# Expert stage of a mixture of experts: two interleaved chains of blocks become one chain, with the next expert's weights gathered slab by slab

### Which function is being tuned?

```python
rprobs = softmax(h @ gate_w.T)                 # 8 experts
topw, topi = top_k(rprobs, 2)
topw = topw / sum(topw)
for e in range(8):                             # FFN = 2048
    w1, w3 = w13[e, :FFN], w13[e, FFN:]
    g = silu(h @ w1.T) * (h @ w3.T)
    out = out + (g @ w2[e].T) * wfull[:, e:e + 1]
```

### Which lines change?

The blocks run in the order of the experts, in one chain. SBUF holds two sets again, in one tensor of twice the width: the upper half is what TensorE reads, the lower half receives the next expert. While an expert's blocks run, block i of it gathers slab i of the next expert, and its last block gathers all slabs that remain. After each step VectorE copies a slab (8192 and 4096 columns in two instructions) to the upper half, for every block: from the lower half if the next block begins an expert, else from the upper half onto itself. The place is read into a register once per block. w1, w3 and w2 of a slab lie together in DRAM and are one gather. The router computes further index tables.

```diff
-                        t.wait_ge(*w13_ld[p][c](k + 1))
+                        if m == 0:
+                            t.wait_ge(*w_first[c](1))
+                        else:
+                            t.wait_ge(*cp13(4 * (m - 1) + c + 1))
...
                     if s2 >= 0:
...
-                        t.wait_ge(*w2_ld[p][c](k + 1))
+                        if m > 0:
+                            t.wait_ge(*cp2(4 * (m - 1) + c + 1))
```

GpSimd:

```diff
+                def slab(place, c, index, sig):
                     g.indirect_dma_start(
+                        out=ws[:, place + c * SLABC:place + (c + 1) * SLABC], out_offset=None, in_=Z["wsl"][c],
+                        in_offset=bass.IndirectOffsetOnAxis(ap=index, axis=0),
+                        bounds_check=last_w, oob_is_err=False).then_inc(sig.h, 16)
+
+                def next_slab(m, c):
+                    if m < NBLK - 1:
+                        if m > 0:
+                            g.wait_ge(*cp13(4 * (m - 1) + c + 1))
+                            g.wait_ge(*cp2(4 * (m - 1) + c + 1))
+                        slab(0, c, Rt.widx(c, m), w_ld[c])
...
                 for m in range(NBLK):
-                    again13(m, 0)
-                    again2(m - 1, 2)
-                    again13(m, 1)
-                    again2(m - 1, 3)
+                    next_slab(m, 0)
+                    next_slab(m, 1)
                     if m > 0:
                         add_rows(m - 1)
-                    again13(m, 2)
-                    again2(m, 0)
+                    next_slab(m, 2)
                     if m + NID < NBLK:
                         ids(m + NID)
-                    again13(m, 3)
-                    again2(m, 1)
+                    next_slab(m, 3)
                     if m + 2 < NBLK:
                         rows(m + 2)
```

VectorE:

```diff
+                def copy_slab(q, lo, n, sig):
+                    o = (q % 4) * SLABC + lo
+                    v.tensor_copy(out=ws[:, WSPAN + o:WSPAN + o + n],
+                                  in_=ws[:, o:o + WSPAN + n][:, bass.ds(at[q // 4 + 1], n)]).then_inc(sig.h, 1)
...
+                    if s % 4 == 0 and s // 4 + 1 < NBLK:
+                        at[s // 4 + 1] = v.value_load(Rt.place_of(s // 4 + 1), min_val=0, max_val=WSPAN)
+                    q = s - 2
+                    if 0 <= q < NS - 4:
+                        v.wait_ge(*w_ld[q % 4](q // 4 + 1))
+                        copy_slab(q, 0, W13C, cp13)
+                    q = s - 3
+                    if 0 <= q < NS - 4:
+                        v.wait_ge(*o_mm(q + 1))
+                        copy_slab(q, W13C, W2C, cp2)
```

More of the change, by code:

```diff
@@ L4 @@
 import concourse.mybir as mybir
+import concourse.bacc as bacc
 from concourse.bass_utils import run_bass_kernel_spmd
@@ L48, in __init__ @@
         self.made = 0
+        self.at = {}
         first = (nc.sbuf_base + 31) // 32 * 32
@@ L67, in end, with sb @@
         sig.pool.insert(0, (sig.h, sig.base + n * sig.step))
-    def sb(self, es, name, shape, dt, high=False):
+    def sb(self, es, name, shape, dt, high=False, room=False):
         size = 1
@@ L81, in sb @@
         es.callback(self.give_back, at, at + size)
+        self.at[name] = at
+        if room:
+            return None
         return self.nc.alloc_sbuf_tensor_at(name, shape, dt, offset=at)
@@ L1021, with xidx, xidxs, place @@
 SLABC = W13C + W2C
+WSPAN = 4 * SLABC
 BIG = 65536.0
[L1023 to L1044, removed]
+NID = 4
+RW, RK = 6, 5
 class Route:
     def __init__(self, K, es):
[L1050 to L1056, removed]
+        self.all = K.sb(es, "R_all", [128, 256], I32, high=True)
+        self.wts = K.nc.alloc_sbuf_tensor_at("R_wts", [128, 2 * RW], F32, offset=K.at["R_all"])
+        self.o = 2 * RW
+    def xidx(self, j):
+        return self.all[:, self.o + j:self.o + j + 1]
+    def xidxs(self):
+        return self.all[:, self.o:self.o + NBLK]
+    def place(self):
+        return self.all[:, self.o + NBLK:self.o + 2 * NBLK]
+    def place_of(self, m):
+        return self.all[0:1, self.o + NBLK + m:self.o + NBLK + m + 1]
+    def widx(self, c, m):
+        o = self.o + 2 * NBLK + c * (NBLK - 1) + m
+        return self.all[:, o:o + 1]
+    def widxs(self, c):
+        o = self.o + 2 * NBLK + c * (NBLK - 1)
+        return self.all[:, o:o + NBLK - 1]
+    def first(self):
+        return self.all[:, 250:251]
+    def pair(self, m):
+        return self.wts[:, 2 * (m % RW):2 * (m % RW) + 2]
+    def tok(self, m):
+        return self.all[:, 251 + m % RK:252 + m % RK]
+def stage_wo_route(K, src, wo, w_ready, W, Z, Rt, ws, ws_ld, shift):
     nc = K.nc
@@ L1072, in stage_wo_route @@
         one_b = K.sb(es, "W_ones", [128, 128], BF16)
-        cst = K.sb(es, "W_cst", [128, 1344], F32)
+        cst = K.sb(es, "W_cst", [128, 1408], F32)
         pri, ereg = cst[:, 0:GE], cst[:, 32:32 + GE]
@@ L1093, in stage_wo_route @@
         big, hit = [K.sb(es, f"W_big{i}", [128, NBLK * NEXP], F32) for i in range(2)]
-        ej, bj, chg, fx, fy = [K.sb(es, f"W_v{i}", [128, NBLK], F32) for i in range(5)]
+        ej, bj, nj, lj, fx = [K.sb(es, f"W_v{i}", [128, NBLK], F32) for i in range(5)]
+        some, nx = [K.sb(es, f"W_e{i}", [128, NEXP], F32) for i in range(2)]
+        last_e = K.sb(es, "W_last", [128, 1], F32)
+        later = cst[:, 1344:1408]
         py = [K.ps(es, f"W_py{i}", [128, D]) for i in range(2)]
@@ L1118, in _ @@
                 for c in range(4):
-                    g.dma_start(out=ws[:, c * SLABC:c * SLABC + W13C], in_=Z["w13"][c][0:128, :]
-                                ).then_inc(ws_ld.h, 16)
-                    g.dma_start(out=ws[:, c * SLABC + W13C:(c + 1) * SLABC], in_=Z["w2"][c][0:128, :]
+                    g.dma_start(out=ws[:, WSPAN + c * SLABC:WSPAN + (c + 1) * SLABC], in_=Z["wsl"][c][0:128, :]
                                 ).then_inc(ws_ld.h, 16)
@@ L1306, in _ @@
                 ever = lambda x: x.rearrange("p (o e) -> p o e", o=1).broadcast_to((128, NBLK, NEXP))
+                evn = lambda x: x.rearrange("p (o e) -> p o e", o=1).broadcast_to((128, NEXP, NEXP))
+                nxt(v.tensor_scalar(out=some[:], in0=nb[:], scalar1=0.0, scalar2=None, op0=ALU.is_gt))
+                nxt(v.tensor_tensor(out=nx[:], in0=ke[:, 0:NEXP], in1=some[:], op=ALU.mult))
+                nxt(v.tensor_reduce(out=last_e[:], in_=nx[:], axis=AX.X, op=ALU.max))
+                nxt(v.scalar_tensor_tensor(out=nx[:], in0=some[:], scalar=-99.0, in1=nx[:], op0=ALU.mult, op1=ALU.add))
@@ L1307, in _ @@
+                nxt(v.tensor_tensor(out=te(big[:, 0:64]), in0=te(later), in1=evn(nx[:]), op=ALU.add))
+                nxt(v.tensor_reduce(out=nx[:], in_=te(big[:, 0:64]), axis=AX.X, op=ALU.min))
                 nxt(v.tensor_tensor(out=te(big[:]), in0=te(kj), in1=ever(inc[:]), op=ALU.is_ge))
                 nxt(v.tensor_reduce(out=ej[:], in_=te(big[:]), axis=AX.X, op=ALU.add))
-                nxt(v.tensor_scalar(out=ej[:], in0=ej[:], scalar1=float(NEXP - 1), scalar2=None, op0=ALU.min))
+                nxt(v.tensor_scalar(out=ej[:], in0=ej[:], scalar1=last_e[:], scalar2=None, op0=ALU.min))
@@ L1316, in _ @@
[L1316 to L1321, removed]
@@ L1322, in _ @@
-                nxt(v.tensor_copy(out=Rt.widx[:], in_=fy[:]))
+                for by_expert, by_block in ((base, bj), (nx, nj), (nb, lj)):
+                    nxt(v.tensor_tensor(out=te(big[:]), in0=te(hit[:]), in1=ever(by_expert[:]), op=ALU.mult))
+                    nxt(v.tensor_reduce(out=by_block[:], in_=te(big[:]), axis=AX.X, op=ALU.add))
+                nxt(v.tensor_tensor(out=bj[:], in0=j128, in1=bj[:], op=ALU.subtract))
+                nxt(v.tensor_scalar(out=fx[:], in0=bj[:], scalar1=pcol, scalar2=None, op0=ALU.add))
@@ new lines, in _ @@
+                nxt(v.scalar_tensor_tensor(out=fx[:], in0=ej[:], scalar=float(T), in1=fx[:], op0=ALU.mult, op1=ALU.add))
+                nxt(v.tensor_copy(out=Rt.xidxs(), in_=fx[:]))
+                nxt(v.tensor_scalar(out=fx[:, 0:1], in0=ej[:, 0:1], scalar1=0.0, scalar2=BIG,
+                                    op0=ALU.is_equal, op1=ALU.mult))
+                nxt(v.scalar_tensor_tensor(out=fx[:, 0:1], in0=ej[:, 0:1], scalar=128.0, in1=fx[:, 0:1],
+                                           op0=ALU.mult, op1=ALU.add))
@@ new lines, in _ @@
+                nxt(v.tensor_scalar(out=fx[:, 0:1], in0=fx[:, 0:1], scalar1=pcol, scalar2=None, op0=ALU.add))
+                nxt(v.tensor_copy(out=Rt.first(), in_=fx[:, 0:1]))
+                nxt(v.tensor_scalar(out=nj[:], in0=nj[:], scalar1=128.0, scalar2=pcol, op0=ALU.mult, op1=ALU.add))
+                nxt(v.tensor_scalar(out=bj[:], in0=bj[:], scalar1=1.0 / 128, scalar2=None, op0=ALU.mult))
+                nxt(v.tensor_scalar(out=lj[:], in0=lj[:], scalar1=-1.0, scalar2=None, op0=ALU.add))
@@ new lines, in _ @@
+                for c in range(4):
+                    nxt(v.scalar_tensor_tensor(out=fx[:], in0=lj[:], scalar=float(c), in1=bj[:], op0=ALU.min,
```

(105 more changed lines are left out.)

14 lines of the change are left out of this document (removed).

### Where does the old version spend its time?

One profiled execution on the slowest core, in us unless ns is written; L12 is line 12 of the kernel. 1 busy time (PEld: TensorE's weight loads), 2 busy tenths in 40 slices (PEclk: granted clock), 3 DMA queues, 4 the chain that ended last, 5 costly groups with the idle time before them and its releaser, 6 DMA issues. The chain is left out here.

```text
span 4031.6 us, 41947 instructions; the slowest of 8 cores (3950.1 to 4031.6 us)
## 1 busy us (share of the span) xinstructions
PE 2655.0 (66%) x13472; PEld 1142.5 (28%) x13472; DVE 1314.2 (33%) x1939; ACT 1338.1 (33%) x1852; POOL 723.9 (18%) x637
## 2 busy tenths in 40 slices
PE   5999737899625329669489977302242424499999
PEld 2333213333112114234144433100010101233443
DVE  3344436455312201112012111476535345300111
ACT  3677625677512102112012211331332333322221
POOL 0000001333100514235245533000211110000000
PEclk9999968999867669889799988656676768699999
DMA  6100154100296494963942557520000003460111
GB/s 142 38 23 23 33 142 161 33 23 28 53 192 111 64 187 67 174 117 56 197 78 35 89 97 147 177 86 8 8 16 8 16 8 120 117 144 32 42 42 37
DMA packets 107937, 319.88 MB, mean 79 GB/s; under 512 B 51710, under 2 KB 52350, under 8 KB 96448
## 3 DMA queue, kind: packets, MB, share of 16 engines
q0 software_dynamic: 64000, 183.11, 25.3%
q1 hardware_dynamic: 43728, 134.07, 10.9%
HBM read 1176.96 MB, written 76.21 MB: 311 GB/s over the span
## 5 line engine op out<-in xcount | busy, mean ns | idle before, releaser
L1989 PE MATMUL C_pmm<-C_xk,C_wk 128*128 128x512 bf16 x256 | 76.9, 473 | 438.1 <-DMA C_wk<-c_wkT 438.1
L1514 PE MATMUL M_ps<-B_wsx,M_xT 128*128 128x512 bf16 x1280 | 298.8, 387 | 80.6 <-DMA B_wsx<-b_w,R_widx 77.2
L1582 DVE TENSOR_TENSOR M_gb<-M_sil,M_ps 128x512 bf16<-128x512 f32 x156 | 107.3, 688 | 695.4 <-PE M_ptg L1525 497.1
L1550 ACT ACTIVATE M_sil<-M_ps 128x512 f32<-128x512 f32 x156 | 93.2, 597 | 655.3 <-PE M_ps L1514 490.2
L391 ACT ACTIVATE B_E<-B_S 128x1024 bf16<-128x1024 f32 (+1 forms) x320 | 275.7, 898 | 79.1 <-PE B_S L349 74.4
L391 ACT ACTIVATE A_E<-A_S 128x1024 bf16<-128x1024 f32 (+1 forms) x320 | 277.0, 897 | 75.0 <-PE A_S L349 71.4
L1514 PE MATMUL M_ps<-B_wsy,M_xT 128*128 128x512 bf16 x1216 | 275.1, 379 | 0.0
L1840 PE MATMUL D_psi<-D_U,D_wi 128*128 128x512 bf16 x1024 | 245.1, 382 | 18.8 <-DMA D_wi<-d_wiT 18.8
L1856 PE MATMUL D_pso<-D_wo,D_inter 128*128 128x512 bf16 x1024 | 221.7, 379 | 0.0
L1556 ACT ACTIVATE M_gT<-M_ptg 128x512 bf16<-128x512 bf16 x156 | 93.1, 597 | 319.5 <-PE M_ptg L1525 315.8
L1514 PEld LDWEIGHTS M_ps<-B_wsx,M_xT 128*128 128x128 bf16 x1280 | 127.2, 100 | 240.2 <-issue 97.2
(11 more groups left out here) (296 smaller groups left out, 4359.5 us busy)
## 6 DMA issues: line engine op xcount, KB each, us to landing
xm<-J_x SPq DMA_DIRECT2D x48, 512.0 KB, 3.0
J_x<-xm SPq DMA_DIRECT2D x32, 512.0 KB, 5.3
H_x<-xin SPq DMA_DIRECT2D x16, 512.0 KB, 3.7
A_rb<-z_rcps SPq DMA_DIRECT2D x32, 256.0 KB, 3.8
J_x<-xin SPq DMA_DIRECT2D x16, 512.0 KB, 5.2
z_r<-J_ru SPq DMA_DIRECT2D x16, 512.0 KB, 2.7
B_rb<-z_rcps SPq DMA_DIRECT2D x32, 256.0 KB, 3.8
W_r<-z_r SPq DMA_DIRECT2D x16, 512.0 KB, 14.6
```

The costliest lines, as they stand in the source:

```text
L1514: mm = t.matmul(ps[s % 2][:], xT[:, dt * 128:(dt + 1) * 128], ws[p][:, o:o + CH], start=(dt == 0), stop=(dt == NDT - 1))
L1550: s.activation(out=sil[:], in_=ps1[k % 2][:], func=AF.Silu).then_inc(sil_done.h, 1)
L1582: v.tensor_tensor(out=gb[s % 2][:], in0=sil[:], in1=ps3[s % 2][:], op=ALU.mult).then_inc(g_done.h, 1)
L1989: mm = t.matmul(pmm[c % 2][:], w[:, di * 128:(di + 1) * 128], src[:, di * T + c * CH:di * T + (c + 1) * CH], start=(di == 0), stop=(di == ...
```

### What were the times without the change?

| | before |
|---|---|
| time, median of 3 runs | 4052.7 us (4023.67 to 4155.37) |
| span of the profiled execution, slowest core | 4031.6 us (the cores: 3950.1 to 4031.6) |
| TensorE matmul busy | 2655.0 us (66%) |
| VectorE busy | 1314.2 us (33%) |
| ScalarE busy | 1338.1 us (33%) |
| GpSimd busy | 723.9 us (18%) |
| GpSimd's DMA queue | 183.11 MB |

### Did it help?

The kernel now needs 3.3% more time.

| | before | after |
|---|---|---|
| time, median of 5 runs each | 4128.06 us | 4185.1 us |
| ratio after / before, 95% interval | | 1.033 (1.0219 to 1.0442) |
| span of the profiled execution, slowest core | 4031.6 us | 4183.3 us |
| ScalarE busy | 1338.1 us | 1757.8 us |
| VectorE busy | 1314.2 us | 1831.3 us |

The kernel became 3.3% slower; 3.8% faster was forecast.

The account below looks back on a forecast made before the run. The expert stage was taken as bound by in-order TensorE, fed by GpSimd's gather queue: 854 + 31 + 60 + 50 + 25 + 8 = 1028 us against 1170, 142 less; from 4052.7 it predicted 3900 us, range 3820 to 4020.

Parts of the forecast that it names:

- transfers fit under 21.9 us of matmuls: Expert stage: one slab per block, about 17 us, arrives during a block's 21.9 us of matmuls, so most bursts go.
- The expert stage was to fall by 142 us: Expert stage: 1028 us after the change against about 1170 before, 142 us less.
- The block's own work: Expert stage: 39 blocks of 21.9 us on TensorE, 854 us; VectorE's 19.5 us a block stays just under 21.9.
- 25 us for what the copies do to GpSimd: Expert stage: VectorE's copies may delay GpSimd's own issues, about 1 us each; 25 us allowed.
- the first wait for token rows (31 us): Expert stage: the first row wait stays after the change, 31 us.
- the index arithmetic (8 us): Ahead of the expert stage's blocks: longer index arithmetic, 8 us added.
- 1028 us for the stage: Expert stage after the change: 854 + 31 + 60 + 50 + 25 + 8 us.
- The rival that was named: Expert stage: VectorE needs 27 to 33 us a block, stage 1200 to 1290, kernel about 4130; slower by over 2%: 0.09.

### Why was the prediction wrong?

**The main cause lies outside the stage that was forecast.** The prediction priced the expert stage and took the rest of the kernel as unchanged: a term put at nothing without a reason. The diff also builds the program as another class, and that class loads a ScalarE table in front of every Ln and every Exp of the norms: 353 loads of 1.283 us in place of 27. The kernel before with only the class changed took 1.0332 (1.0307 to 1.0357) of its time, the same 3.3% as the whole change; the changed kernel with one set named for both functions took 0.9854 (0.9832 to 0.9877). So the loads cost the changed kernel 4.8%, about 190 us, and turned a gain of 1.5% into a loss of 3.3%. Of the 7.1 points between forecast (3.8% faster) and result, they are 4.8. The trace before has 27 loads, and its norms run Ln and Exp back to back; the line was in the diff and wasn't read as something that costs time.

The Trainium skill, ScalarE: Activation LUTs, "What ACT_TABLE_LOAD costs", gives 1283 ns for a load and 1380 ns of drain with it. The trace agrees on the load; the next activation starts 0.02 us after it, so no drain is seen here. The Trainium skill, ScalarE: Activation LUTs, "Table sets: the hidden batching unit", says that one set holds both exp and ln; the run that names it has 27 loads in place of 353.

**The step that failed inside the stage: "transfers fit under 21.9 us of matmuls".** The expert stage was to fall by 142 us. With the table loads removed it fell by 27 us on core 3, the slowest of before, and over the eight cores its mean went from 1128 to 1133 us. A slab, one quarter of an expert's weights (3.15 MB), had been put at 17 us, to be hidden under a block's 21.9 us of matmuls. Its packets took 16.1 to 20.2 us (core 7, kernel after), and one with no other slab ahead of it 21.4 us on average from the start of its issue, which just about fits. But it has no block to arrive in. VectorE's wait ahead of the copy for block m+1 asks for the slab issued during block m, in every block and not only in the last of an expert, and the issue itself waits for the copies of the block before. So a few steps of 5.4 us lie between the two: VectorE was at the wait 12.0 us after the start of the issue on average (10.0 to 14.3). VectorE is in order, so the products for TensorE stand behind that wait. Each of the 28 slabs that moved stopped it, by 10.6 us on average, 297 us in all. With the same transfers and copies, but the wait placed a block later, the stage of core 3 fell from 1142.8 to 988.2 us; with no slab moved at all it took 871.2.

Two stops from the trace of the kernel after, core 7, first VectorE and then GpSimd (start, length, instruction, idle before and its releaser):

```profile
1598.24 0.14 DVE L1576 CAST R_all<-R_wts 128x1 int32<-128x1 f32 x1
1607.67 3.43 DVE L1586 COPY B_ws<-B_ws 128x8192 bf16 x2 [9.28 <-DMA B_ws<-b_wsl,R_all]
1611.01 0.68 DVE L1599 TENSOR_TENSOR M_gb<-M_sil,M_ps 128x512 bf16<-128x512 f32 x1
1625.00 3.43 DVE L1586 COPY B_ws<-B_ws 128x8192 bf16 x2 [13.31 <-DMA B_ws<-b_wsl,R_all]
```

```profile
1584.90 2.55 POOL L1458 DMA_INDIRECT B_ws<-b_wsl,R_all  x1 [0.27 <-issue]
1587.72 1.62 POOL L1452 DMA_INDIRECT M_xrow<-z_h,R_all  x1 [0.27 <-issue]
1589.61 0.99 POOL L1458 DMA_INDIRECT B_ws<-b_wsl,R_all  x1 [0.27 <-issue]
```

The copy at 1607.67 waits for the slab issued at 1584.90: VectorE is there at 1598.4, the slab's last packet ends at 1606.7. The copy at 1625.00 waits for the slab issued at 1589.61, whose packets run only from 1605.5 to 1624.5, behind those of the first.

**The block's own work was right.** The sum had 39 blocks of 21.9 us, 854 us, with copies that fit under them. With no slab moved and every copy made, the stage took 863 us on most cores. Copies of 8192 and 4096 columns took 2.29 and 1.22 us, against 2.4 and 1.2 forecast; VectorE was busy 81 of 100 us at full pace. That is 17.8 us a block where 19.5 was said (the terms named for it add up to 19.1).

**A term that was mis-sized: 25 us for what the copies do to GpSimd.** The issues did slow down, from 1.0 us to 1.9 on average and 3.3 to 3.5 at worst, but no run shows that this cost the stage anything. Where no slab moved, the issues took 2.5 us and the stage 863. Where slabs moved and the copies were cut to 256 and 128 columns, the issues were back at 1.0 us and the slabs landed no sooner after them (21.3 us against 21.6). The sum had no term for what the copies did cost: with them cut, core 3's stage fell by 127 us, from 1142.8 to 1016.1, and TensorE's wait behind them from 136 to 63 us: VectorE, with 3.0 us less to do in a step, held TensorE up less around each wait for a slab. The two effects overlap: 155 us for the wait's place and 127 for the copies' length are more than the 272 us that the slabs cost in all (1142.8 - 871.2).

The Trainium skill, SBUF — State Buffer, "SBUF: two separate sides", says that VectorE in a two-port mode locks GpSimd out of the port pair they share, so that it can't write descriptors, and names an fp32 copy as such a case. The bf16 copies here agree with it: issues of 1.0 us beside short copies, 1.9 beside long ones.

**Two smaller points.** The forecast counted the first wait for token rows (31 us) and the index arithmetic (8 us) into its 1028 us for the stage, while the 1170 us beside it begin after both; like for like it was 989 us, and 1143 was measured with the table loads removed. And the slowest core of before (stage 1170 us) was the one with the most to gain: the stages of the others took 1099 to 1154 us, so that a chain that takes every core 1115 to 1150 could win little.

**The rival that was named** (copies and issues exclude each other, or long copies run at half the short one's rate; 4130 us) had the right side and nearly the size, for a wrong reason: the long copies ran at the short one's rate, and without the table loads all that the copies and waits do left the kernel 1.5% faster.

**What stays open.** The rest of the kernel, with the table loads removed, is shorter than before by 39 us on average over the cores. The program class and the lines that name the table set are the candidates, and no run separates them. So the gain of 1.5% isn't shown to come from the new block order.

### What carries over to other kernels?

Read a diff's lines on how the program is built like any other line, and count the instructions of each engine by kind before and after; table loads are worth a count of their own wherever Ln and Exp alternate, and naming the set that holds both is one line in each stage. When a transfer is moved ahead to hide it, measure its time against the distance from its issue to the first wait that asks for it, not against the period in which it recurs. A wait put into the stream of an engine that also serves the critical path stops that path even in the rounds in which the data isn't needed.

### What did the runs show of the hardware?

- A bf16 copy of 8192 columns in SBUF takes 2.29 us and one of 4096 columns 1.22 us, 0.26 ns for each further column. While such copies run, an indirect DMA issue on GpSimd takes up to 3.49 us in place of 1.0, also one whose indices are all out of bounds and that moves nothing: 2.5 us on average over 148 such issues.
- A gather of 3.15 MB on GpSimd's queue took 21.4 us on average from the start of its issue to its last packet, 3.1 of them before the first packet; issued behind another such gather it took 32 to 46 us (28 gathers on core 7, kernel after).
- The stops cost TensorE more than their own length: with 28 slabs moved it waited 211 us for VectorE in the stage and its matmuls, the same in number, were busy 931 us at a granted clock of 0.89; with no slab moved they were busy 864 us at 0.99 (core 3).
- A table load takes 1.283 us and the next activation follows after 0.02 us; in a stage whose ScalarE had idle time, six in each token tile used that time up and made the tile 3.3 us longer (12.1 us in place of 8.8 on average over 16 tiles).
